# Loading the query and key rows of a head in six transfers that share a source partition, in place of twelve single ones

## The chip, the cores and the metric

The kernel runs on one core of one Trainium2 chip. The metric is device microseconds from start to end of one execution; the number given for a kernel is the median of several runs. The engines named below are TensorE (PE, matrix multiplication; PEld is its weight load), VectorE (DVE), ScalarE (ACT), GpSimd (POOL), SyncE (SP, which only starts transfers here and whose rows are marked SPq), and the 16 DMA engines that carry every transfer.

## The reference

The input is 32 images of 128 channels by 48 by 48 pixels. Two blocks follow one another, each added to its input.

```python
x = x + conv_block(group_norm(x))        # 1x1 conv, dynamic 3x3 conv, 1x1 conv
x = x + attention_block(group_norm(x))

# attention_block: 8 heads of 16 channels, windows of 8x8 pixels
qkv  = xf @ w_qkv.T + b_qkv
attn = einsum('bhxyqd,bhxykd->bhxyqk', q * scale, k9)   # k9: the 3x3 windows around
attn = softmax(where(vmask, attn, -1e9))
out  = einsum('bhxyqk,bhxykd->bhxyqd', attn, v9)
out  = out @ w_proj.T + b_proj
```

The change concerns only how queries and keys reach the place where the attention scores are computed.

## The kernel before, in words

One image is worked off in two units, one for each group `g` of four heads (`HG = 4`, head `j` of the group). The body of the program repeats for each image: first the scores of group 1, then those of group 0, while the convolution block of the next image, its queries, keys and values run beside them. A unit has 80 slots (20 score steps by 4 heads). The order inside a unit is written in tables: `PLAN` puts every side job (normalising, convolution pieces, queries and keys, values, projection) into a slot, and `MAX_AT` says how many of the next unit's row maximum steps stand in a slot (none in the first 12). The tables fix the order on each engine; the time is set by semaphores.

Queries and keys are computed in fp32, in six chunks of 384 columns, and each is split into three bf16 parts, high, middle and low (`split_h`, `split_m`, `split_l`), whose sum is the fp32 value. Partitions 0 to 63 of these tiles hold the queries of the group's four heads (16 partitions a head), partitions 64 to 127 the keys. A score is a matmul over 96 rows: six products of parts, each over 16 channels. `Q_PARTS = "hhhmml"` and `K_PARTS = "hmlhmh"` say which part of the queries stands against which part of the keys in each block of 16 rows of `q_rows` and `k_rows`. `load_rows` (L496 to L508) carries the parts there: for each of four heads, six blocks, one transfer for `q_rows` (L507) and one for `k_rows` (L508), so 48 transfers of 16 partitions by 2304 bf16 values, 72 KB each, in every unit. They are called a burst below.

SP starts all transfers of the program in one order. The burst of the next unit stands at the start of a unit; it waits until the three parts are complete and until the scores that read the old rows are done. Behind it on SP stand: in the unit of group 0, the store of the last third of an image (`store`, L529, `out<-x_old`); in the unit of group 1, the load of the next image but one (L493) and the eight transfers that copy values (`load_side_v`, L525).

Three places wait for these transfers:

- PE, at the first row maximum step of each head (`max_step`, a wait on `s_rows[j]`, the semaphore of one head).
- ACT, before it writes the first chunk of the next `split_h` (L924), because the burst still reads the old one.
- POOL, at the copy `x_old<-x_new` (L647), which waits for the store; behind it on POOL stand the additions `x_new` (L625) of the next image, for which ACT (`rest`, L936) and DVE (`bn`, L993) wait.

The matmuls of every kind are issued from one helper line, L687; the tile names tell them apart: `mxp` is a row maximum step, `score` a score step, `acc_a` and `acc_b` the outputs, `misc` the side jobs.

Of the kernel before, what the change touches and what calls it, by code (L numbers as in the profile page):

```python
# [31 lines left out]
BF16 = mybir.dt.bfloat16  # L32
# [6 lines left out]
HW = H * W  # L39
# [5 lines left out]
D = C // HEADS  # L45
# [5 lines left out]
HG = 4  # L51
SCALE = D ** -0.5


Q_PARTS = "hhhmml"
K_PARTS = "hmlhmh"
ROWS_QK = D * len(Q_PARTS)
ROWS_MAX = ROWS_QK
ROWS_MASK = ROWS_QK + 2
ROWS_ALL = ROWS_MASK + NW  # L60
# [66 lines left out]
def key_cols(c):  # L127

    lo, hi = max(c - 1, 0), min(c + 1, NW - 1)
    return lo, hi - lo + 1  # L130
# [165 lines left out]
def misc(part, it, piece):  # L296

    n = JOBS[part][piece]
    return it * PER_LOOP + n if part == "body" else n


def unit_of(piece, g, a):

    if piece[0] == "MT":
        return 2 * a + g + 1
    return 2 * (a + 1) + piece[1]


def build(nc, x, w_qkvT, b_qkv, w_projT, b_proj, wcT, bc, wkk, bkk, wckT, bck, b_ad, wfT, bf,
# [3 lines left out]
    with ExitStack() as ctx:  # L313
        def sb(name, shape, dt=FP32):
            return ctx.enter_context(nc.sbuf_tensor(name, shape, dt))
# [4 lines left out]
        def sem(name):  # L320
            return ctx.enter_context(nc.semaphore(name))


        q_rows = sb("q_rows", [128, HEADS, HW], BF16)
        k_rows = sb("k_rows", [128, HEADS, HW], BF16)

        split_h = sb("split_h", [128, HW], BF16)
        split_m = sb("split_m", [128, HW], BF16)
        split_l = sb("split_l", [128, HW], BF16)
        rest = [sb(f"rest{n}", [128, CHUNK]) for n in range(2)]  # L330
        v_tok = [sb(f"v_tok{n}", [128, N_VT, HEADS, D + 1]) for n in range(2)]
        probs = [sb(f"probs{n}", [128, HG, 512]) for n in range(2)]
# [84 lines left out]
        s_rows = [sem(f"head_rows_loaded{j}") for j in range(HG)]  # L417
# [28 lines left out]
        for r in range(4):  # L446
            part = slice(CM * r, CM * r + CM)
# [34 lines left out]
        def row_tokens(t, b, par, col, n):  # L482

            at = (b * NW + col) * PAIR + par
            return t[:, at:at + (n - 1) * PAIR + 2 * M - 1:2]
# [3 lines left out]
        def _(sp):  # L489
# [5 lines left out]
            def load_rows(u, g, first):  # L495

                n_split, n_read = (CHUNKS * (u + 1)), (START + N_EXP * (u - 1))
                sp.wait_ge(s_h, n_split)
                sp.wait_ge(s_m, n_split)
                sp.wait_ge(s_l, n_split)  # L500
                if not first:
                    sp.wait_ge(s_sc, n_read)
                part = {"h": split_h, "m": split_m, "l": split_l}
                for j in range(HG):
                    for r in range(len(Q_PARTS)):
                        rows = slice(D * r, D * r + D)
                        sp.dma_start(q_rows[rows, g * HG + j, :], part[Q_PARTS[r]][D * j:D * j + D, :]).then_inc(s_rows[j], 16)  # L507
                        sp.dma_start(k_rows[rows, g * HG + j, :], part[K_PARTS[r]][64 + D * j:64 + D * j + D, :]).then_inc(s_rows[j], 16)  # L508

            def load_max(u, g):  # L510

# [169 lines left out]
        def _(pe):  # L681
            def mm(o, lhsT, rhs, start=True, stop=True):

                m = lhsT.shape[-1]
                for c in range(0, m, TILE):
                    part = slice(c, min(c + TILE, m))
                    last = nc.tensor.matmul(o[part, :], lhsT[:, part], rhs, start=start, stop=stop, skip_group_check=True)  # L687
                return last
# [76 lines left out]
            def max_step(u, n, g):  # L765

                kind, j, b, cols = MAX_STEPS[n]
                slot = g * HG + j
                q, k = q_rows[0:ROWS_QK, slot, :], k_rows[0:ROWS_QK, slot, :]
                if n % (N_MAX // HG) == 0:  # L770
                    pe.wait_ge(s_rows[j], 16 * 2 * len(Q_PARTS) * (u + 1))
                if n >= MAX_BANKS:
                    pe.wait_ge(s_mr, N_MAX * u + n - MAX_BANKS + 1)
                t = mxp[n % MAX_BANKS]
                at = 0
                for c in cols:
                    lo, cnt = key_cols(c)
                    if kind == "pair":
                        w = cnt * PAIR
                        last = mm(t[:, at:at + w], q[:, (b * NW + c) * PAIR:(b * NW + c + 1) * PAIR],  # L780
                                  k[:, (b * NW + lo) * PAIR:(b * NW + lo) * PAIR + w])
                    else:
                        w = cnt * M
                        for half, (qb, qp, kb, kp) in enumerate(SIDE_SETS[b]):
                            last = mm(t[M * half:M * half + M, at:at + w], row_tokens(q, qb, qp, c, 1), row_tokens(k, kb, kp, lo, cnt))
                    at += w
                last.then_inc(s_mx, 1)
# [109 lines left out]
        def _(act):  # L897
            def piece(p, part, it, a, g, odd):
# [5 lines left out]
                n = misc(part, it, p)  # L904
                t = mp
                if kind == "QK" and p[2] == 0 and not (part == "first" and p[1] == 0):
                    for j in range(HG):
                        act.wait_ge(s_rows[j], 16 * 2 * len(Q_PARTS) * unit_of(p, g, a))
                if kind == "V" and p[2] == 0 and part != "first":
                    act.wait_ge(s_pv, START + N_STEPS * (unit_of(p, g, a) - 2))  # L910
                act.wait_ge(s_full, n)
# [324 lines left out]
```

## Time and profile before

| | |
|---|---|
| median of 3 runs | 5095.15 us (5086.41 to 5102.85) |
| the profiled execution's own time | 5128.09 us |
| its span, first to last instruction | 5126.3 us |
| PE busy | 4387.6 us, 86% |
| DVE busy | 3768.8 us, 74% |
| ACT busy | 3234.0 us, 63% |
| POOL busy | 1169.9 us, 23% |
| share of 16 DMA engines, main queue | 35.7% |
| mean granted TensorE clock | 0.944 |

Busy time is an average over stretches with different limits. What a transfer costs is read from the stretch in which something waits for it, so the rows below are mostly of one image, from 2031 to 2188 us of the span, beside totals over the whole execution. A number in square brackets behind a row of the timeline is the idle time of that engine ahead of it and what ended it. An idle engine that is not the one that ends the stretch costs nothing.

### The profile page before, as it was taken

What the parts mean: (1) busy time and instruction counts of PE and PEld (TensorE: products, weight loads), DVE (VectorE), ACT (ScalarE), POOL (GpSimd) and SP (SyncE); (2) the same over time, 40 slices, a digit from 0 to 9 for tenths busy, and PEclk for the clock granted to TensorE, in tenths of its full rate; (3) what the DMA queues carried; (4) which work ended last, traced back from release to release, by engine and by line L of the source; (5) the groups of instructions that cost most, each with busy time, mean ns of one, the idle gap of its engine ahead of it and who ended that gap; (6) DMA issues with size and microseconds to landing.
All of it is one profiled execution on the core that took longest, in us unless ns stands there. A gap on an engine that the chain in (4) does not pass through costs nothing.

```text
span 5126.3 us, 239128 instructions
## 1 busy us (share of the span) xinstructions
PE 4387.6 (86%) x107416; PEld 2607.2 (51%) x107416; DVE 3768.8 (74%) x8391; ACT 3234.0 (63%) x6689; POOL 1169.9 (23%) x1484
## 2 busy tenths in 40 slices
PE   5888888888888888888888888888888888888888
PEld 1455555555555555555555555555555555555554
DVE  3687777777777877777777778777777777787774
ACT  1566666666656666666666566666566666666666
POOL 1222222222222222222222222222222222222220
PEclk9899999999999999999999999999999999999999
DMA  2334333344343343333443433433334434334422
GB/s 53 52 71 84 65 68 64 63 77 81 61 73 59 65 84 68 65 65 62 78 78 62 74 57 67 84 69 65 65 60 79 81 59 74 59 65 84 74 51 46
DMA packets 185839, 347.72 MB, mean 68 GB/s; under 512 B 69376, under 2 KB 119168, under 8 KB 180720
## 3 DMA queue, kind: packets, MB, share of 16 engines
q1 hardware_dynamic: 184816, 332.42, 35.7%
q8 instruction: 844, 13.83, 1.1%
q14 instruction: 179, 1.47, 0.1%
HBM read 38.85 MB, written 37.75 MB: 15 GB/s over the span
## 4 chain that ended last, share of the span: by engine, by line
SPq 33%; PE 23%; DVE 22%; issue 5%; POOL 4%; DMA 4%; ACT 4%; ACTq 0%; POOLq 0%; DVEq 0%
SPq L507 17%; SPq L508 16%; DVE max_pair L1120 9%; PE misc L687 7%; PE mxp L687 7%; PE score L687 5%; PE acc_b L687 3%; DMA k_rows<-split_h 2%; DVE xn L1038 2%; DMA out<-x_old 2%; PE acc_a L687 2%; DVE rest L1085 2%; DVE bn L993 2%; DVE max_side L1120 2%; POOL split_l L630 2%
## 5 line engine op out<-in xcount | busy, mean ns | idle before, releaser
L958 ACT ACTIVATE probs<-score 128x512 f32<-128x512 f32 (+2 forms) x5120 | 2558.6, 533 | 925.6 <-PE score L687 867.3
L1120 DVE TENSOR_REDUCE max_pair<-mxp 128x1 f32<-128x384 f32 (+1 forms) x3840 | 1976.1, 571 | 931.6 <-PE mxp L687 918.0
L687 PE MATMUL score<-q_rows,k_rows 104*32 104x256 bf16 (+2 forms) x36864 | 1899.3, 276 | 258.4 <-ACT probs L958 204.0
L687 PE MATMUL mxp<-k_rows,q_rows 96*32 96x384 bf16 (+1 forms) x30720 | 1638.9, 295 | 265.6 <-DMA k_rows<-split_h 145.5
L687 PEld LDWEIGHTS score<-q_rows,k_rows 104*32 104x32 bf16 x36864 | 929.9, 98 | 1088.9 <-ACT probs L958 633.2
L687 PEld LDWEIGHTS mxp<-k_rows,q_rows 96*32 96x32 bf16 x30720 | 786.0, 98 | 672.8 <-DVE max_pair L1120 295.6
L687 PE MATMUL acc_a<-probs,v_tok 128*17 128x256 f32 (+4 forms) x15360 | 993.3, 341 | 18.5 <-DVE turned L1141 16.7
L687 PE MATMUL acc_b<-probs,v_tok 128*17 128x256 f32 (+2 forms) x8704 | 545.3, 324 | 0.1
L687 PEld LDWEIGHTS acc_a<-probs,v_tok 128*17 128x17 f32 x15360 | 431.2, 99 | 168.4 <-issue 64.4
L630 POOL TENSOR_TENSOR split_l<-rest,split_m 128x384 bf16<-128x384 f32 x384 | 355.2, 932 | 666.8 <-DVE split_m L1088 402.6
L924 ACT ACTIVATE split_h<-misc,qk_b 128x384 bf16<-128x384 f32 x384 | 223.3, 581 | 414.2 <-DMA k_rows<-split_h 222.6
L687 PE MATMUL misc<-xn,qk_w 128*32 128x384 f32 x3072 | 329.6, 503 | 77.4 <-DVE turned L1097 34.6
L638 POOL TENSOR_TENSOR divided<-turned,den 128x384 f32<-128x384 f32 x192 | 176.1, 917 | 951.6 <-DVE den L1144 951.6
L617 POOL TENSOR_TENSOR rest<-rest,split_h 128x384 f32<-128x384 f32 x192 | 176.1, 917 | 858.7 <-ACT rest L929 858.7
L1120 DVE TENSOR_REDUCE max_side<-mxp 128x2 f32<-128x384 f32 (+1 forms) x768 | 342.8, 500 | 1.6 <-PE mxp L687 1.4
L1120 DVE TENSOR_REDUCE max_set<-mxp 128x2 f32<-128x384 f32 (+1 forms) x768 | 343.1, 497 | 0.6 <-PE mxp L687 0.6
L687 PEld LDWEIGHTS acc_b<-probs,v_tok 128*17 128x17 f32 x8704 | 250.2, 103 | 158.6 <-issue 64.5
L625 POOL TENSOR_TENSOR x_new<-rest,x_in 128x288 f32<-128x288 f32 x256 | 202.8, 797 | 338.7 <-ACT rest L936 336.2
L993 DVE BATCH_NORM_STATS2 bn<-x_new 128x6 f32<-128x384 f32 x192 | 106.0, 552 | 145.8 <-POOL x_new L625 142.5
L917 ACT ACTIVATE f_rows<-misc,bc 96x384 f32<-96x384 f32 x192 | 111.1, 579 | 161.4 <-PE misc L687 155.8
L936 ACT ACTIVATE rest<-misc,bf_sb 128x288 f32<-128x288 f32 x256 | 128.4, 502 | 121.0 <-POOL x_new L625 62.5
L1139 DVE STREAM_TRANSPOSE turned<-acc_a 128x512 f32<-128x512 f32 x192 | 136.5, 711 | 86.5 <-PE acc_b L687 69.3
(78 smaller groups left out, 3042.6 us busy)
## 6 DMA issues: line engine op xcount, KB each, us to landing
q_rows<-split_h SPq DMA_DIRECT2D x768, 72.0 KB, 2.6
k_rows<-split_h SPq DMA_DIRECT2D x768, 72.0 KB, 2.6
x_in<-in_x SPq DMA_DIRECT2D x32, 1152.0 KB, 6.7
k_rows<-split_m SPq DMA_DIRECT2D x512, 72.0 KB, 2.6
q_rows<-split_m SPq DMA_DIRECT2D x512, 72.0 KB, 2.6
out<-x_old SPq DMA_DIRECT2D x96, 384.0 KB, 2.7
v_tok<-v_tok SPq DMA_DIRECT2D x256, 102.0 KB, 4.9
k_rows<-split_l SPq DMA_DIRECT2D x256, 72.0 KB, 2.6
```

What stands on the lines that cost most here:

```text
L507: sp.dma_start(q_rows[rows, g * HG + j, :], part[Q_PARTS[r]][D * j:D * j + D, :]).then_inc(s_rows[j], 16)
L508: sp.dma_start(k_rows[rows, g * HG + j, :], part[K_PARTS[r]][64 + D * j:64 + D * j + D, :]).then_inc(s_rows[j], 16)
L617: pool.tensor_tensor(rest[k % 2][:, :], rest[k % 2][:, :], split_h[:, cols], ALU.subtract).then_inc(s_rest, 1)
L625: pool.tensor_tensor(x_new[:, cols], rest[n % 2][:, 0:Y_COLS], x_in[:, cols], ALU.add).then_inc(s_new, 1)
L630: pool.tensor_tensor(split_l[:, cols], rest[k % 2][:, :], split_m[:, cols], ALU.subtract).then_inc(s_l, 1)
L638: pool.tensor_tensor(dst, blocks[:, :, 0:D], per_token, ALU.mult).then_inc(s_div, 1)
L687: last = nc.tensor.matmul(o[part, :], lhsT[:, part], rhs, start=start, stop=stop, skip_group_check=True)
L924: nc.scalar.activation(split_h[:, k * CHUNK:(k + 1) * CHUNK], t[:, 0:CHUNK], ACT.Identity, bias=qk_b[:, hg:hg + 1]).then_inc(s_h, 1)
L958: nc.scalar.activation(probs[s % 2][:, j, 0:w], score[n % 2][:, 0:w], ACT.Exp).then_inc(s_ex, 1)
L993: last = nc.vector.bn_stats(bn6[:, k, :], src[:, k * CHUNK:(k + 1) * CHUNK])
L1120: nc.vector.tensor_reduce(dst, src, AX.X, ALU.max, negate=True).then_inc(s_mr, 1)
L1139: nc.vector.transpose(turned[:, cuts[0]], acc[0][:, 0:A_COLS * PAIR])
```

## The change

The three parts become one tile, `split[128, 3, 2304]`, with the old names as views of its three planes. The rows of a head are grouped differently. `ROW_BLOCKS` lists three blocks: the high part of the keys against high, middle and low of the queries (48 rows); the middle part of the keys against high and middle of the queries (32 rows); the low part of the keys against the high part of the queries (16 rows). Inside a block the parts of one channel stand in neighbouring rows. One transfer brings all query rows of a block, since the parts of a channel lie side by side in its partition; another brings the key rows, reading the same row two or three times. The six products are the same, and so are the 96 rows and their bytes.

```diff
-Q_PARTS = "hhhmml"
-K_PARTS = "hmlhmh"
-ROWS_QK = D * len(Q_PARTS)
+ROW_BLOCKS = [(0, 3, 0), (48, 2, 1), (80, 1, 2)]
+ROWS_QK = D * 6
+LOADS_HEAD = 2 * len(ROW_BLOCKS)
...
-        split_h = sb("split_h", [128, HW], BF16)
-        split_m = sb("split_m", [128, HW], BF16)
-        split_l = sb("split_l", [128, HW], BF16)
+        split = sb("split", [128, 3, HW], BF16)
+        split_h, split_m, split_l = split[:, 0, :], split[:, 1, :], split[:, 2, :]
...
-                part = {"h": split_h, "m": split_m, "l": split_l}
                 for j in range(HG):
-                    for r in range(len(Q_PARTS)):
-                        rows = slice(D * r, D * r + D)
-                        sp.dma_start(q_rows[rows, g * HG + j, :], part[Q_PARTS[r]][D * j:D * j + D, :]).then_inc(s_rows[j], 16)
-                        sp.dma_start(k_rows[rows, g * HG + j, :], part[K_PARTS[r]][64 + D * j:64 + D * j + D, :]).then_inc(s_rows[j], 16)
+                    q_from, k_from = slice(D * j, D * j + D), slice(64 + D * j, 64 + D * j + D)
+                    for row, n, k_part in ROW_BLOCKS:
+                        rows = slice(row, row + n * D)
+                        q_src = split[q_from, 0:n, :]
+                        k_src = split[k_from, k_part, :].unsqueeze(1).to_broadcast([D, n, HW])
+                        sp.dma_start(q_rows[rows, g * HG + j, :], q_src).then_inc(s_rows[j], 16)
+                        sp.dma_start(k_rows[rows, g * HG + j, :], k_src).then_inc(s_rows[j], 16)
```

The two waits on `s_rows[j]` (on PE and on ACT) count 6 transfers a head (`LOADS_HEAD`) where they counted 12. The tables of slots are untouched, and the orders on PE, DVE, ACT and POOL are the same.

What SP issues for the first head of a burst before the change. A name is destination and source, then the destination's partitions and elements; the brackets hold the semaphores waited for.

```order
L507 DMA q_rows<-split_h 16x2304 [waits split_l_ready,scores_ready,split_m_ready,split_h_ready]
L508 DMA k_rows<-split_h 16x2304
L507 DMA q_rows<-split_h 16x2304
L508 DMA k_rows<-split_m 16x2304
L507 DMA q_rows<-split_h 16x2304
L508 DMA k_rows<-split_l 16x2304
L507 DMA q_rows<-split_m 16x2304
L508 DMA k_rows<-split_h 16x2304
L507 DMA q_rows<-split_m 16x2304
L508 DMA k_rows<-split_m 16x2304
L507 DMA q_rows<-split_l 16x2304
L508 DMA k_rows<-split_h 16x2304
```

The same head after the change (the line numbers are one higher).

```order
L508 DMA q_rows<-split 48x1x2304 [waits split_l_ready,scores_ready,split_m_ready,split_h_ready]
L509 DMA k_rows<-split 48x1x2304
L508 DMA q_rows<-split 32x1x2304
L509 DMA k_rows<-split 32x1x2304
L508 DMA q_rows<-split 16x2304
L509 DMA k_rows<-split 16x2304
```

Twelve transfers of 16 rows became two of 48, two of 32 and two of 16. The wait ahead of the first is unchanged.

On SP, the end of a burst in the unit of group 0 and the store behind it, before the change:

```order
L507 DMA q_rows<-split_m 16x2304
L508 DMA k_rows<-split_m 16x2304
L507 DMA q_rows<-split_l 16x2304
L508 DMA k_rows<-split_h 16x2304
L529 DMA out<-x_old 128x768 [waits misc_taken]
```

And after it:

```order
L509 DMA k_rows<-split 32x1x2304
L508 DMA q_rows<-split 16x2304
L509 DMA k_rows<-split 16x2304
L530 DMA out<-x_old 128x768 [waits misc_taken]
L516 DMA q_rows<-side_hl 1x72x128 [waits row_max_split]
```

The store keeps its place behind the burst; 24 transfers stand ahead of it where 48 stood.

## Rows read from the trace of the kernel before

**Rows 1.** The page: the chain that ended last, shares by engine
```profile
SPq 33%; PE 23%; DVE 22%; issue 5%; POOL 4%; DMA 4%; ACT 4%; ACTq 0%; POOLq 0%; DVEq 0%
```

**Rows 2.** Waits, whole span: who waited for whom, total us, times, longest us
```profile
POOL x_old L647 <- DMA out<-x_old: 343.9, 30, 34.0
...
ACT split_h L924 <- DMA k_rows<-split_h: 222.6, 31, 9.2
...
PE mxp L687 <- DMA k_rows<-split_h: 145.5, 62, 4.2
...
DVE bn L993 <- POOL x_new L625: 142.5, 36, 33.4
```

**Rows 3.** Timeline of SP, one burst in group 0's unit: start, us, instruction
```profile
2031.23 0.61 SPq L507 DMA_DIRECT2D q_rows<-split_h  x1
2031.89 0.59 SPq L508 DMA_DIRECT2D k_rows<-split_h  x1
...
2038.21 0.89 SPq L508 DMA_DIRECT2D k_rows<-split_h  x1
...
2042.94 1.38 SPq L507 DMA_DIRECT2D q_rows<-split_m  x1
...
2064.97 0.59 SPq L508 DMA_DIRECT2D k_rows<-split_h  x1
2065.60 0.78 SPq L529 DMA_DIRECT2D out<-x_old  x1
```

**Rows 4.** The page, DMA issues: tiles, count, KB each, median us to landing
```profile
q_rows<-split_h SPq DMA_DIRECT2D x768, 72.0 KB, 2.6
```

**Rows 5.** Timeline of one image: rows ended by a store or a burst
```profile
2068.68 2.19 POOL L647 TENSOR_SCALAR x_old<-x_new,p_b 128x2304 f32<-128x2304 f32 x1 [11.99 <-DMA out<-x_old]
...
2071.84 0.50 ACT L936 ACTIVATE rest<-misc,bf_sb 128x288 f32<-128x288 f32 x1 [3.46 <-POOL x_new L625]
...
2072.52 0.56 DVE L993 BATCH_NORM_STATS2 bn<-x_new 128x6 f32<-128x384 f32 x1 [4.76 <-POOL x_new L625]
...
2073.73 0.51 PE L687 MATMUL mxp<-k_rows,q_rows 96*32 96x384 bf16 x4 [4.74 <-DVE max_pair L1120]
...
2125.25 0.73 PE L687 MATMUL mxp<-k_rows,q_rows 96*32 96x256 bf16 x16 [2.01 <-DMA k_rows<-split_h]
...
2152.14 0.58 ACT L924 ACTIVATE split_h<-misc,qk_b 128x384 bf16<-128x384 f32 x1 [8.39 <-DMA k_rows<-split_h]
...
2153.73 0.62 PE L687 MATMUL score<-q_rows,k_rows 104*32 104x256 bf16 x8 [6.69 <-ACT probs L958]
```

**Rows 6.** Windows of one image: stretch, engines' busy us, clock, DMA share, GB/s
```profile
2031.20:2068.40 37.20, 34.33 (x828) 20.64 (x832) 28.56 (x62) 24.05 (x48) 6.53 (x13) 1.00 0.68 119
2068.40:2079.40 11.00, 6.26 (x100) 3.47 (x96) 4.62 (x9) 2.68 (x6) 5.27 (x5) 0.69 0.01 2
2079.40:2114.10 34.70, 31.51 (x806) 18.37 (x798) 30.76 (x71) 25.01 (x55) 11.27 (x13) 1.00 0.02 4
2114.10:2143.70 29.60, 26.21 (x744) 17.12 (x744) 18.50 (x40) 20.58 (x41) 1.68 (x2) 1.00 0.63 98
2143.70:2158.70 15.00, 8.27 (x184) 4.81 (x176) 6.74 (x16) 4.24 (x10) 1.83 (x2) 0.77 0.83 181
2158.70:2188.10 29.40, 27.76 (x723) 16.39 (x716) 28.45 (x69) 24.38 (x54) 9.90 (x11) 1.00 0.06 21
sum 156.90, PE 134.33 PEld 80.80 DVE 117.62 ACT 100.95 POOL 36.46; mean PE 22.39 PEld 13.47 DVE 19.60 ACT 16.82 POOL 6.08
```

**Rows 7.** Windows of one microsecond behind a burst, columns as in rows 6
```profile
2153.00:2154.00 1.00, 0.27 (x8) 0.22 (x12) 0.00 (x0) 1.00 (x3) 0.74 (x1) 0.50 1.08 387
```

**Rows 8.** Issue time on SP by tile: ns min/median/max, first and last start
```profile
L525 SPq DMA_DIRECT2D v_tok<-v_tok x256: 600/646/1514, 124.7 to 4965.1; - x128
L529 SPq DMA_DIRECT2D out<-x_old x96: 333/344/1663, 300.4 to 5123.6; - x96
L508 SPq DMA_DIRECT2D k_rows<-split_h x768: 521/590/2157, 91.8 to 5032.3; - x192
```

## What the change was predicted to do

> **What bounds the kernel now.** I read the chain of waits first, then the totals of the waits, then one image in the timeline and in windows. A third of the chain that ended last is SP issuing transfers [rows 1], although PE is the busiest engine. The totals say who stands still for them [rows 2]: POOL waits for the store 30 times, 343.9/30 = 11.5 us each; ACT waits for the key rows 31 times, 222.6/31 = 7.2 us; PE waits for a head's rows 62 times, 145.5/62 = 2.35 us. With 32 images of two units each, these are one store, one overwrite of `split_h` and two first heads per image.
>
> The timeline shows why. SP issues a burst of 48 transfers from 2031.23 to 2065.56 us, 34.3 us, and only then the store [rows 3]. One issue and the gap behind it take 0.633 us (from 2031.23 over 48 rows, without the longer ones); 48 of them would be 30.4 us, so longer issues such as those of 0.89 and 1.38 us add 13%. A transfer lands 2.6 us after its issue [rows 4], so the last head is there 33.7 + 2.6 = 36.3 us after the burst began and the first 11 x 0.633 + 2.6 = 9.6 us after.
>
> I name three places by what the delay does there [rows 5].
> A: POOL stands 11.99 us until the store has landed, then makes its copy and the additions; ACT stands 3.46 us, DVE 4.76 us and PE 4.74 us behind it.
> B: ACT stands 8.39 us before it may overwrite `split_h`, PE 6.69 us behind ACT.
> C: PE stands 2.01 us for the first head's rows.
> After the waits in A and B the granted clock of PE falls to 0.69 and 0.77 in the mean of the stretch [rows 6]; in one microsecond at B it is 0.50, which is 1.2 in place of 2.4 GHz [rows 7]. PE is then busy without getting far, so the stretch costs more than its idle time.
>
> **The change part by part.** *Issue.* 24 transfers stand where 48 did, the bytes are the same. The trace has no transfer from 16 partitions into 48. The bounds of its issue come from the nearest rows: 0.344 us for a store of 128 partitions, 0.646 us for a copy from 64 partitions in 3 pieces each, 0.590 us for a row transfer now [rows 8]. More rows in a transfer do not lengthen its issue there, so I keep 0.633 us with the gap: 24 x 0.633 = 15.2 us, and 17.2 us with 13% for the long ones.
>
> *Data.* A burst carries 48 x 73.7 KB = 3.54 MB. Two rows of windows lie in bursts: 119 GB/s at a DMA share of 0.68 (with one store in it) and 98 GB/s at 0.63 [rows 6]. At these rates a burst is 29.7 or 36.1 us, so if transfers of 16 source partitions cannot go faster than they have been seen to, nothing is gained. That is the lower bound of the gain. The upper one is that data follow the issue: 3.54 MB in 17.2 us is 206 GB/s, less than the 387 GB/s seen where values and an image are loaded [rows 7]. Between them I take the rate at which the engines would be busy throughout: 98/0.63 = 156 GB/s, so 22.7 us. I take it because the share of 0.63 leaves a third of the engines' time free while landing stays at 2.6 us, and because 119/0.68 = 175 GB/s lies near it. With about 2 us for the last landing (2.6 less the 0.6 us of its data), the last head arrives after 24.7 us in place of 36.3, 11.6 us sooner; the first head after 12 x 73.7 KB / 156 GB/s = 5.7, so 7.7 us in place of 9.6.
>
> The Trainium skill speaks against this. Its page "SBUF — State Buffer", section "Door 1: The DMA port swizzle (why `[64,N]` ≈ `[32,N]`)", says that the partitions of a transfer decide how many of 16 ports it reaches, 4 for partitions 0 to 15, and gives 104 GB/s for such a transfer. Every query or key source here is such a band of 16 partitions, and at 104 GB/s a burst would stay at 34.0 us (an estimate from that page). Queries lie in partitions 0 to 63 and keys in 64 to 127, which by that section are different ports, so the two could overlap; the row of 119 GB/s is already above one band's rate.
>
> *Place A.* The store is issued some 17 us after the burst's start and lands behind its data, near 2057 us, when POOL begins to wait for it (2068.68 - 11.99 = 2056.69). The copy of 2.19 us is done near 2060, long before ACT came to stand (2071.84 - 3.46 = 2068.38) [rows 5]. What is left to the stretch is its work: 100 matmuls in 11.00 us, where the next stretch does 806 in 34.70 us, 23.2 a microsecond [rows 6]. 100/23.2 = 4.3 us, so 6.7 us go.
>
> *Place B.* The rows are there 11.6 us sooner and ACT waits 8.39 us for them, so the wait ends. 184 matmuls at 23.2 are 7.9 us in place of 15.00, so 7.1 us go.
>
> *Place C.* Each first head is 1.9 us sooner, of a wait of 2.35 us in the mean. Twice per image 3.8 us; I take 3.5, since some waits are shorter than that.
>
> The image shown waits longer than the mean: 4.76 us against 142.5/36 = 4.0 at A on DVE, 8.39 against 7.2 at B. I take off 0.8 and 1.2. An image gives 6.7 + 7.1 + 3.5 - 2.0 = 15.3 us, and 31 images 474 us; the first burst gives some 2 us more. Of the profiled execution's 5128 us 4652 remain. Its median is 5095.15/5128.09 = 0.9936 of that, which makes 4622; I say 4620 us.
>
> *What is late next.* The image shown would take 156.9 - 15.3 = 141.6 us. The stretch after A keeps PE busy 31.51/34.70 = 91%, so the 4.3 + 7.9 us left of A and B hold 11.1 us of PE in place of 6.26 + 8.27; of the 134.33 us in the sum 130.9 stay, 92%. DVE has 117.62 us, 83%, but 28.45 of 29.40 us in the last stretch, so it holds that one [rows 6]. I see no further gain there. One tile in place of three changes no instruction of an engine, and I cost it at nothing: its three planes are written and read by the same instructions as before.
>
> **The rivals.**
> 1. *The bands of 16 partitions hold the rate down, and more so in a row.* Now an engine reads one row and then one from the other half; after the change three rows of one partition come one after another, and all engines read the same band meanwhile. Going for it: the rate in bursts was never above 119 GB/s in a window of 30 us [rows 6]. Against it: landing shows no growing queue [rows 4], and a third of the engines' time was free. At 98 GB/s a burst takes 36.1 + 2 = 38.1 us, 1.8 more than now, which A and B pay in each of 31 images: 112 us. A first head takes 9.0 + 2 - 9.6 = 1.4 us longer, 62 times: 87 us. That is 5128 + 199 = 5327, or 5290 us on the median's scale. It decides from below 3.54 MB/34.3 us = 103 GB/s, where a burst lasts as long as now. By the page's own 104 GB/s (0.9 us more on each first head, 56 us) the time would be about 5150.
> 2. *A part of the gain only.* At 119 GB/s a burst takes 29.7 + 2 = 31.7 us, 4.6 sooner. B keeps 3.8 us of its 8.39, A keeps some 2 us since POOL has slack, the first heads gain nothing (7.4 + 2 = 9.4). That is about 4.6 us at B, 4.7 at A, 9.3 in all, 288 us for 31 images: about 4810. A wait that takes the place of these on DVE, which is near full in two stretches, would end alike. Against it: the DMA share of 0.63.
> 3. *The transfers are hidden anyway,* and the three waits only move. Against it speak the idle PE in rows 5 and the low clock behind it; then no change, 5095.
> 4. *Data follow the issue.* The burst takes 17.2 us, the waits at C go too (4.7 in place of 3.5 us), and PE rises to 95%: 20 us an image, 620 us, 4508 or 4480 on the median's scale.
>
> **How the numbers follow.** Forecast with rival 4 at its lower end, 4450 to 4740: 0.66. Below 4450: 0.03. Part of the gain, 4740 to 5080: 0.16. Within 0.3% (5080 to 5110; 0.3% is about what a measurement of this kernel tells from no change): 0.04. Slower, rival 1: 0.11. The range that should hold 8 in 10 is 4450 to 5080; the likeliest case alone has 4450 to 4740. Faster 0.85, same 0.04, slower 0.11.
>
> **What would show it.** Right: SP's part of the chain falls from 33% to below 15%; POOL's wait for the store falls from 343.9 to under 100 us and ACT's for the rows from 222.6 to under 30; the burst's issue takes 15 to 20 us; the DMA share in bursts is above 0.85; the mean clock rises above 0.97. Wrong: issues of about 1.2 us or more, which would mean that rows and not transfers cost issue time; landing of 5 us and more that grows along the burst with a rate still near 110 GB/s, which would be rival 1; waits gone but the time hardly moved, which would be DVE or PE.

## The result, and the profile after

The changed kernel takes 4648.57 us in the median (4645.85 to 4653.87), the kernel before beside it 5099.0 us (5086.41 to 5119.14). The ratio is 0.9115, with a 95% interval of 0.9083 to 0.9146: 8.9% faster. The profiled execution took 4653.87 us, 474.2 us less than the 5128.09 us of before.

The page of the changed kernel: span, busy time by engine, the main queue, the chain that ended last by engine, and two of the lines on issues (destination and source, count, KB each, median us to landing):

```profile
span 4652.1 us, 237592 instructions
PE 4248.7 (91%) x107416; PEld 2567.9 (55%) x107416; DVE 3763.1 (81%) x8391; ACT 3231.1 (69%) x6689; POOL 1175.1 (25%) x1484
q1 hardware_dynamic: 160240, 332.32, 35.6%
PE 45%; DVE 31%; ACT 7%; issue 5%; SPq 4%; DMA 3%; POOL 2%; ACTq 0%; DVEq 0%; POOLq 0%
q_rows<-split SPq DMA_DIRECT2D x256, 216.0 KB, 4.2
q_rows<-split SPq DMA_DIRECT2D x256, 72.0 KB, 3.2
```

The bytes of the main queue are what they were, and so is the share of the DMA engines (35.6% against 35.7%). SP's part of the chain is 4% where it was 33% [rows 1]; PE and DVE now hold 76% of it. Landing takes longer than the 2.6 us of before [rows 4].

The waits of the changed kernel over the whole span (who, for whom, total us, times, longest us):

```profile
POOL x_old L648 <- DMA out<-x_old: 133.1, 30, 24.2
...
DVE bn L994 <- POOL x_new L626: 41.5, 6, 33.5
...
PE score L688 <- issue: 25.6, 24, 2.8
PE mxp L688 <- issue: 24.0, 23, 2.5
PE mxp L688 <- DMA k_rows<-split: 12.0, 26, 1.7
PE acc_b L688 <- issue: 7.8, 6, 2.7
PE misc L688 <- issue: 5.7, 8, 2.3
PE acc_a L688 <- issue: 4.9, 7, 1.2
```

Against [rows 2]: ACT's wait for the key rows, 222.6 us before, has no row any more. PE's wait for a head's rows fell from 145.5 to 12.0 us. POOL still waits for the store, but 133.1 us in place of 343.9, and DVE's wait behind POOL fell from 142.5 to 41.5 us, of which 33.5 us are one wait at the start. Five rows are new: PE stands with "issue" as the cause 68.0 us in all (25.6 + 24.0 + 7.8 + 5.7 + 4.9), where the trace of before has no such row for PE.

The burst of group 0 in one image, SP's timeline (start, us, instruction):

```profile
2001.71 0.68 SPq L508 DMA_DIRECT2D q_rows<-split  x1
2002.43 0.63 SPq L509 DMA_DIRECT2D k_rows<-split  x1
2003.10 1.42 SPq L508 DMA_DIRECT2D q_rows<-split  x1
2004.57 1.55 SPq L509 DMA_DIRECT2D k_rows<-split  x1
...
2024.80 0.85 SPq L509 DMA_DIRECT2D k_rows<-split  x1
2025.69 0.58 SPq L530 DMA_DIRECT2D out<-x_old  x1
```

The store stands 24.0 us behind the first transfer; before it was 34.4 us [rows 3]. The issues are not of one length: in this burst the third and the fourth transfer of each head take 1.35 to 1.56 us.

One image in windows, cut at the starts and ends of the two bursts (columns as in [rows 6]):

```profile
2001.70:2027.00 25.30, 23.98 (x572) 14.38 (x576) 20.35 (x44) 17.88 (x36) 6.53 (x13) 1.00 0.86 160
2027.00:2075.50 48.50, 45.37 (x1162) 26.93 (x1158) 43.50 (x98) 33.78 (x72) 16.66 (x18) 1.00 0.04 11
2075.50:2101.00 25.50, 23.09 (x668) 15.50 (x672) 15.20 (x34) 17.88 (x36) 1.68 (x2) 1.00 0.80 136
2101.00:2141.60 40.60, 38.27 (x996) 23.32 (x991) 38.67 (x91) 31.30 (x67) 11.97 (x14) 1.00 0.26 71
sum 139.90, PE 130.72 PEld 80.13 DVE 117.72 ACT 100.84 POOL 36.84; mean PE 32.68 PEld 20.03 DVE 29.43 ACT 25.21 POOL 9.21
```

An image takes 139.9 us where it took 156.90 [rows 6]. PE is idle for 9.2 us of it (139.90 - 130.72), before 22.6. The granted clock is 1.00 in every stretch, so the two stretches at 0.69 and 0.77 are gone with the waits ahead of them, and PE's own busy time with it, from 134.33 to 130.72 us. All transfers in the two burst windows move 160 and 136 GB/s, before 119 and 98. The windows of group 0's unit hold bytes of stores too; by the packets of 4608 bytes, which are those of the rows, the rows alone move 140 and 133 GB/s, before 95 and 94.

### The profile page after: what moved, and what is told of

It is laid out like the page before. It is cut to its first block, busy times and chain, and to the rows that moved or that the text cites. A ratio compares the mean times of both kernels' runs of the same rounds, so it can differ in the third digit from the quotient of the medians.

```text
span 4652.1 us, 237592 instructions
## 1 busy us (share of the span) xinstructions
PE 4248.7 (91%) x107416; PEld 2567.9 (55%) x107416; DVE 3763.1 (81%) x8391; ACT 3231.1 (69%) x6689; POOL 1175.1 (25%) x1484
## 3 DMA queue, kind: packets, MB, share of 16 engines
q1 hardware_dynamic: 160240, 332.32, 35.6%
## 4 chain that ended last, share of the span: by engine, by line
PE 45%; DVE 31%; ACT 7%; issue 5%; SPq 4%; DMA 3%; POOL 2%; ACTq 0%; DVEq 0%; POOLq 0%
DVE max_pair L1121 15%; PE misc L688 13%; PE mxp L688 13%; PE score L688 10%; PE acc_a L688 5%; PE acc_b L688 4%; ACT probs L959 3%; DVE max_side L1121 3%; DVE xn L1039 2%; DVE max_set L1121 2%; DMA k_rows<-split 2%; SPq L508 2%; DVE rest L1086 2%; DVE bn L994 2%; SPq L509 1%
## 5 line engine op out<-in xcount | busy, mean ns | idle before, releaser
L688 PE MATMUL score<-q_rows,k_rows 104*32 104x256 bf16 (+2 forms) x36864 | 1878.6, 271 | 115.9 <-ACT probs L959 36.9
L688 PE MATMUL mxp<-k_rows,q_rows 96*32 96x384 bf16 (+1 forms) x30720 | 1594.0, 286 | 60.4 <-issue 24.0
L688 PE MATMUL acc_a<-probs,v_tok 128*17 128x256 f32 (+4 forms) x15360 | 974.0, 335 | 16.3 <-DVE turned L1142 8.5
L631 POOL TENSOR_TENSOR split<-rest,split 128x384 bf16<-128x384 f32 x384 | 355.7, 933 | 704.6 <-DVE split L1089 402.5
L688 PE MATMUL acc_b<-probs,v_tok 128*17 128x256 f32 (+2 forms) x8704 | 503.8, 301 | 8.0 <-issue 7.8
L925 ACT ACTIVATE split<-misc,qk_b 128x384 bf16<-128x384 f32 x384 | 223.3, 581 | 218.4 <-PE misc L688 211.3
L1121 DVE TENSOR_REDUCE max_side<-mxp 128x2 f32<-128x384 f32 (+1 forms) x768 | 343.9, 502 | 15.0 <-PE mxp L688 14.7
L618 POOL TENSOR_TENSOR rest<-rest,split 128x384 f32<-128x384 f32 x192 | 176.5, 919 | 651.5 <-ACT rest L930 651.5
L1086 DVE SCALAR_TENSOR_TENSOR rest<-misc,qk_b,split 128x384 f32<-128x384 f32 x192 | 118.2, 616 | 83.1 <-ACT split L925 80.0
L688 PE MATMUL misc<-v_w,xn 128*32 128x128 f32 x4608 | 163.1, 278 | 19.8 <-ACT v_tok L941 13.1
L688 PE MATMUL misc<-att,p_w 128*32 128x384 f32 x1536 | 168.1, 494 | 13.2 <-DVE turned L1098 7.7
```

What stands on the lines that cost most here:

```text
L618: pool.tensor_tensor(rest[k % 2][:, :], rest[k % 2][:, :], split_h[:, cols], ALU.subtract).then_inc(s_rest, 1)
L631: pool.tensor_tensor(split_l[:, cols], rest[k % 2][:, :], split_m[:, cols], ALU.subtract).then_inc(s_l, 1)
L925: nc.scalar.activation(split_h[:, k * CHUNK:(k + 1) * CHUNK], t[:, 0:CHUNK], ACT.Identity, bias=qk_b[:, hg:hg + 1]).then_inc(s_h, 1)
L1086: nc.vector.scalar_tensor_tensor(out=rest[k % 2][:, :], in0=t[:, 0:CHUNK], scalar=qk_b[:, hg:hg + 1], in1=split_h[:, cols], op0=ALU.add, o ...
L1121: nc.vector.tensor_reduce(dst, src, AX.X, ALU.max, negate=True).then_inc(s_mr, 1)
```

## The experiments

The kernel before was run beside each of these on the same chip; the ratios are to it.

**Two heads grouped, two not.** In each of two kernels two of the four heads have the changed transfers and two the old ones, so a burst has 36 transfers. `SINGLE_HEADS` is (2, 3) in the first kernel and (0, 1) in the second.

```diff
                 for j in range(HG):
...
+                    if j in SINGLE_HEADS:
+                        for r in range(len(Q_PARTS)):
...
+                        continue
```

The waits on PE and ACT count the transfers of each head accordingly.

> Heads 0 and 1 of a burst load in six grouped transfers, heads 2 and 3 in twelve single ones: 36 transfers, the same bytes, computation unchanged. Theory (the time hangs on when the burst ends and when its first head lands): the burst lasts half of 24.0 and half of 34.3 us, some 29 us; the first head lands as in the changed kernel, so place C stays cured, while B keeps some 2 us of ACT's wait and A some 4 us, since POOL had under 1 us of slack left in the changed kernel. 4650 + 31 x 6.5 = 4850 us, 4780 to 4920. Rival (the number of transfers counts, each costing the same wherever it stands): 4649 + (5099 - 4649)/2 = 4874, and the same for the opposite order of heads. Rival (only the first head's arrival counts): as the changed kernel, 4650.

> The opposite order: heads 0 and 1 single, heads 2 and 3 grouped, again 36 transfers. Theory: the burst ends at the same time as with the grouped heads first, some 29 us, so A and B are alike, but the first head lands 9.6 us after the burst's start as before the change, and place C comes back with 62 waits of up to 2.35 us: 4850 + 130 = 4980 us, 4900 to 5030; PE's wait for key rows rises from 12 us to above 100. Rival (each transfer costs the same wherever it stands): the same time as with the grouped heads first. Rival (only the first head counts): 5099.

Grouped first: 4820.13 us, ratio 0.9417 (0.9388 to 0.9446). Grouped last: 4831.07 us, ratio 0.9435 (0.9407 to 0.9464). The time of the first came out as expected, but not its wait at B: ACT waits 161.4/31 = 5.2 us an image there, where some 2 were expected. The second is far better than its theory allowed. The waits, first of the kernel with the grouped heads first:

```profile
POOL x_old L656 <- DMA out<-x_old: 280.2, 28, 29.1
...
ACT split L933 <- DMA k_rows<-split: 161.4, 31, 7.0
...
PE mxp L696 <- DMA k_rows<-split: 16.1, 27, 1.6
```

and of the kernel with the grouped heads last:

```profile
POOL x_old L656 <- DMA out<-x_old: 189.1, 30, 29.3
...
PE mxp L696 <- DMA k_rows<-split: 147.2, 63, 4.1
...
ACT split L933 <- DMA k_rows<-split: 54.8, 20, 5.5
...
PE score L696 <- issue: 24.2, 17, 4.1
```

The same time is waited in different places. With the first heads early, place C is empty (16.1 us) and A and B keep most of theirs; with the first heads late, C keeps its 147.2 us in full and A and B shrink. The two times differ by 0.2%, which the intervals do not tell from nothing. So the waits stand in series ahead of one event, the end of the burst: who has waited at C comes later to A and B and waits less there. The burst ends at nearly the same time in both: from the first issue to the last landing it takes 32.4 us and 32.0 us in the median of 64 bursts, against 37.1 us before and 26.8 us in the changed kernel. The equality of the times is not exact bookkeeping, though: PE stands for "issue" 44.5 us in the second kernel (24.2 us is its largest row) and 3.4 us in the first, so a loss of another kind stands on one side. Taking these 41 us off, a late first head would look no worse at all.

The rival that counts transfers also forecast equal times, but half-way between the two kernels, at 4874 us. On 5099 us the ratios are 4802 and 4811 us: about two thirds of the gain came with about half of the shortening. Why more than half came was not tried.

**Half of the rows.** The kernel before, where from the third unit on the second half of each head's transfers is left out. A burst has 24 single transfers and half the bytes. Half of the rows then stay those of the first image.

```diff
-                    for r in range(len(Q_PARTS)):
+                    for r in range(len(Q_PARTS) if u < 2 else len(Q_PARTS) // 2):
```

The waits on PE and ACT count the transfers accordingly.

> The kernel before, with 24 single transfers in a burst from the third unit on: the last three of six row blocks keep the rows of the first image, so half of the bytes are left out. Theory: the burst is then 24 x 0.633 us and the long issues, 17 us, seven us shorter than in the changed kernel, and since hardly a wait on rows was left there (12 us on PE, none on ACT) the time is that of the changed kernel less those: 4625 to 4650 us. Rival (row traffic itself slows the engines, or the longer landing of the grouped transfers still costs): 4560 or less. Rival (the copies of three rows from one partition gain something beyond the shorter burst): above 4680.

4548.71 us, ratio 0.8886 (0.8864 to 0.8908). This is 2.3 points below the changed kernel's 0.9115, with intervals apart, so the expectation of 4625 to 4650 us missed, and the rival of 4560 us or less came out: with half the bytes there was more to be had than the change got. Both kernels start 24 transfers in a burst, so the number of transfers alone does not set the time; the burst lasts 20.0 us here, to the last landing, and 26.8 us in the changed kernel. At the median of before of 5099 us the distance is 117 us. The page's busy times and two of PE's rows say where most of it is:

```profile
PE 4211.2 (93%) x107416; PEld 2531.4 (56%) x107416; DVE 3753.0 (83%) x8391; ACT 3228.0 (71%) x6689; POOL 1175.4 (26%) x1484
...
PE mxp L692 <- DMA k_rows<-split_h: 2.3, 1, 2.3
PE mxp L692 <- issue: 2.2, 4, 0.6
```

PE's "issue" is 6.8 us over all tiles here (2.2 is its largest row) and 68.0 in the changed kernel, its wait for rows 2.3 and 12.0: 71 us. PE's busy time is 37.5 us less (4211.2 against 4248.7), at a granted clock of 0.991 against 0.992. The two profiled spans lie 104.5 us apart (4652.1 less 4547.6), so these rows hold nearly all of it. What lengthens PE's busy time in the changed kernel was not tried.

**The store on a queue of its own.** The kernel before, where in the body ACT starts the store of the last third, so that it no longer stands behind the burst on SP. This takes away place A alone.

```diff
-                    if p[0] == "P" and p[2] == 1:
+                    if p[0] == "P" and p[2] == 1 and not (part == "body" and g == 0):
...
+            def store_last_band(a, part, it):
+                b = BANDS - 1
+                wait_taken(act, part, it, ("P", b, 1))
+                act.dma_start(out_v[bass.ds(a, 1), :, b * BAND:(b + 1) * BAND].rearrange("a c n -> c (a n)"),
+                              x_old[:, b * BAND:(b + 1) * BAND]).then_inc(s_out, 16)
```

> The kernel before, but ACT starts the store of the last third of an image, in place of SP behind the burst (30 images). The burst stays at 48 single transfers, computation unchanged. Theory: place A goes alone, 6.7 less 0.8 us an image: 5099 - 30 x 5.9 = 4922 us, 4880 to 4970; POOL's wait for the store falls from 344 us to under 60, the waits of ACT and PE for rows stay at 223 and 146 us or grow a little. Rival (the waits only move: what A gives is waited for at B, since the burst of the next unit is bound elsewhere): 5060 or more. Rival (A carries most of the gain, with the low clock behind it): below 4850.

4978.89 us, ratio 0.9724 (0.9695 to 0.9752). On 5099 us that is 141 us less, 4.7 us for each of the 30 images that the edit touches. Its waits:

```profile
ACT split_h L924 <- DMA k_rows<-split_h: 213.3, 31, 8.7
...
PE mxp L687 <- DMA k_rows<-split_h: 146.3, 62, 3.7
...
POOL x_old L647 <- DMA out<-x_old: 74.1, 28, 35.8
...
DVE bn L1001 <- POOL x_new L625: 41.5, 6, 33.5
```

A is gone (DVE's wait behind POOL is down to 41.5 us, as in the changed kernel), while B and C are as they were. POOL's wait for the store is 74.1 us, where under 60 were expected. A is a place with its own price: the store stands behind the burst of group 0's unit, while B waits for the burst of group 1's.

**The transfers alone.** A kernel of transfers and nothing else, from a tile `split` of 128 partitions by 3 planes; nothing of the reference is computed. It runs ten series, each ended by a wait for its last landing, and all ten three times.

```diff
+            for again in range(3):
+                for n, phase in enumerate(phases):
+                    for dst, src in phase:
+                        sp.dma_start(dst, src).then_inc(done[n], 16)
+                    sp.wait_ge(done[n], 16 * len(phase) * (again + 1))
```

> Transfers alone, nothing of the reference computed: ten bursts in a row, three times, each waited for before the next; then a constant is stored to the output. The bursts: 48 single transfers; the 24 grouped ones; the 24 grouped ones cut to 16 columns; then 16 transfers of 32 rows (2.36 MB) from one band of 16 partitions (0 to 15, two parts each), from bands 0 and 32 in turn, from bands 0 and 16 in turn, from bands 0 and 64 in turn, from 32 partitions (one part each), from 32 partitions into one band of 16; last 4 transfers of 128 partitions (2.36 MB). Theory (all engines of a transfer share the few ports of its band, queries and keys overlap in part): one band 22 us at some 105 GB/s, bands 0 and 32 the same, bands 0 and 16 and bands 0 and 64 clearly faster (13 to 18 us), 32 partitions 10 to 13 us, bound by issue at 16 x 0.633, into one band 22 us, 128 partitions 6 to 8 us; 48 single 33 to 36 us, grouped 23 to 26 us, cut to 16 columns 15 to 18 us. Rival (an engine needs 0.45 us for a row of 4608 bytes, whatever the band): all five of the 32-row bursts and the one into one band near 14.5 + 2 us. Rival (SP's issue sets it, long issues come from elsewhere): every burst at 0.63 to 0.72 us a transfer, the grouped one 17 us alone, and the cut one as long as the grouped one.

Windows of this kernel, one series each, in its second round. No engine works but SP, so behind the length come two columns of zero busy time, the clock, the DMA share and GB/s. In order: the 48 single transfers of a burst; the 24 grouped ones; the same 24 with 16 columns only; 16 transfers of 144 KB from one band of 16 partitions; from bands at 0 and 32 by turns; at 0 and 16; at 0 and 64; 16 transfers from 32 partitions into 32; 16 from 32 partitions into 16; 4 from 128 partitions into 128.

```profile
207.70:240.09 32.39, 0.00 (x0) 0.00 (x0) 1.00 0.71 110
240.09:265.56 25.47, 0.00 (x0) 0.00 (x0) 1.00 0.79 139
265.56:281.82 16.26, 0.00 (x0) 0.00 (x0) 1.00 0.03 2
281.82:306.89 25.07, 0.00 (x0) 0.00 (x0) 1.00 0.90 94
306.89:332.21 25.32, 0.00 (x0) 0.00 (x0) 1.00 0.89 93
332.21:346.78 14.57, 0.00 (x0) 0.00 (x0) 1.00 0.79 163
346.78:361.62 14.84, 0.00 (x0) 0.00 (x0) 1.00 0.82 159
361.62:373.73 12.11, 0.00 (x0) 0.00 (x0) 1.00 0.83 195
373.73:397.04 23.31, 0.00 (x0) 0.00 (x0) 1.00 0.91 101
397.04:404.48 7.44, 0.00 (x0) 0.00 (x0) 1.00 0.79 317
```

Nearly all series came out as the theory said; one band took 25 us where 22 were expected, and the 48 single transfers 32.4 us where 33 to 36 were. Neither rival fits: one had one band near 16.5 us, the other the grouped burst at 17 us. Three things follow. The issue of 24 transfers costs 16.26 us with hardly any bytes and 25.47 us with all of them: the grouped burst is held by its data, the single one (48 issues in 32.39 us, at a DMA share of 0.71) by SP. Then, the rate belongs to the band of partitions that is read: 94 GB/s from one band, 93 when a second band 32 partitions higher joins it, 163 and 159 when it is 16 or 64 higher. The same holds for the side that is written, with 101 GB/s into 16 partitions. The Trainium skill, "SBUF — State Buffer", section "Door 1: The DMA port swizzle (why `[64,N]` ≈ `[32,N]`)", says just this, that partitions 32 apart share a port and those 16 or 64 apart do not, and the measured rates agree. Last, since queries lie in one half and keys in the other, a burst is not bound to one band, but neither does it get the 159 GB/s of two: it gets 139.

**Orders of the transfers alone.** The same kernel with seven orders of the 24 grouped transfers: by head, by block, two heads mixed, keys one block behind the queries, and so on. Nothing of the reference is computed.

```diff
+            [t for j in range(HG) for b in range(3) for t in (q(j, b), k(j, b))],
...
+            [t for pr in pairs for b in range(3) for j in pr for t in (q(j, b), k(j, b))],
...
+            [t for b in range(3) for j in range(HG) for t in (q(j, b), k(j, b))],
```

> Transfers alone, nothing of the reference computed: the 24 grouped transfers of a burst in seven orders, three times, then a constant stored to the output. Orders: 1 as in the changed kernel; 2 the key blocks rotated by one against the query blocks; 3 heads 0 and 1, then 2 and 3, block by block; 4 the same with rotated key blocks; 5 all four heads block by block; 6 pairs of heads with query and key blocks mixed; 7 as in 1, smallest block first. Theory (the ports of the source bands set the pace, and a band of queries, one of keys and those of the neighbouring head are four different sets): 1 takes 25.4 us again, the orders that mix heads (3, 4, 6) 18 to 21 us, near the 15.2 us of issue and the last landing; 2 and 7 stay within 2 us of 1; 5 is between. Rival (the destination's ports count as much, and queries and keys of one block go to the same rows): 2 and 4 gain 3 us or more, 3 gains nothing. Rival (an order changes nothing, since the engines run in step through whatever is queued): all seven within 1 us.

All seven lie between 24.3 and 25.3 us in the second round. The first, by head, and the third, two heads mixed:

```profile
184.70:209.94 25.24, 0.00 (x0) 0.00 (x0) 1.00 0.80 140
...
235.23:259.56 24.33, 0.00 (x0) 0.00 (x0) 1.00 0.81 146
```

Mixing the heads does not help: the theory of 18 to 21 us missed, and the rival by which an order changes nothing, all within 1 us, came out. What holds 24 grouped transfers at 140 to 146 GB/s in every order stays open.

**The values later.** In the changed kernel 65 of the 68 us of PE's new "issue" gaps lie in the unit of group 1, and 28 us lie 32 to 36 us behind the burst's start, where the load of the next image and the eight transfers of values follow the burst. In one such place the timeline of the changed kernel shows:

```profile
2100.59 0.59 SPq L492 DMA_DIRECT2D x_in<-in_x  x1
2101.22 7.52 SPq L526 DMA_DIRECT2D v_tok<-v_tok  x8
...
2109.80 0.83 PE L688 MATMUL acc_b<-probs,v_tok 128*17 128x256 f32 x11 [0.71 <-issue]
```

The DMA queues of the same kernel from 2105 to 2110 us (packets, MB, share of the engines):

```profile
q1 hardware_dynamic: 1567, 0.96, 91.2%
q8 instruction: 1, 0.02, 1.7%
```

The second queue is one of instructions by the profile's name for it; I read its packets of 16 KB as pieces of the engines' code. One such piece came while the main queue kept the engines 91% busy. Of the 68 gaps 65, with 67.5 of the 68.0 us, end 1.2 to 1.8 us after the end of such a piece. With 844 pieces in 4652 us, one every 5.5 us, chance would put about one gap in nine there. The theory is that PE's code comes late because it waits behind data. To test it, the value transfers were moved from slot 31 to slot 60 of that unit, behind a store, away from the burst and the image; the changed kernel was run once more beside it, and the same edit was made in the kernel before.

```diff
-                    if p == ("V", 0, V_STEPS - 1):
-                        load_side_v(a + 1, 1 - odd, part, it)
...
+                    if p == ("P", 0, 1) and part in ("body", "close") and g == 1:
+                        load_side_v(a + 1, 1 - odd, part, it)
```

> The changed kernel once more, on the chip of the two that follow, to compare them with: 0.9115 of the kernel before, 0.908 to 0.915, by every theory.

> The changed kernel, but SP starts the eight copies of values behind the first store of an image (slot 60 of the unit of group 1) in place of slot 31, where they follow the burst and the image load; the next unit needs them only from its fifth score step on. Computation unchanged. Theory (what the shorter burst does not give, against the kernel with half of the rows, is mostly PE standing without code: each of the 55 longer gaps of PE that end on nothing the profile shows ends 1.2 to 1.8 us behind a 16 KB code transfer, 28 of their 66 us stand 32 to 36 us behind the start of group 1's burst, where the copies and the image load run): PE's waits marked issue fall from 68 to 30 to 40 us, and 25 to 45 us go: 0.903 to 0.907 of the kernel before. Rival (those gaps are covered by slack of the other engines, since DVE holds that stretch): within 0.2% of the changed kernel. Rival (the copies collide with something worse where they are put, such as the maximum rows at slot 72): slower than the changed kernel.

> The kernel before with the same copies started later. Theory (PE waits at place B for the rows while the image load and the copies begin, so code arrives meanwhile; the trace of before has no wait of PE marked issue): no change, 0.997 to 1.003 of the kernel before. Rival (fewer transfers behind the burst speed its last rows up): 0.98 to 0.99.

The changed kernel again: 4650.46 us, ratio 0.9131 (0.911 to 0.9152). With the values later: 4619.98 us, ratio 0.9064 (0.9045 to 0.9083), 0.7% under it, and so faster than both kernels. The same edit in the kernel before: 5097.92 us, ratio 1.0006 (0.9993 to 1.002), nothing. PE's rows with the values later:

```profile
PE mxp L688 <- DMA k_rows<-split: 20.8, 31, 1.8
PE mxp L688 <- issue: 15.4, 22, 1.6
PE score L688 <- issue: 13.7, 17, 2.1
```

"issue" is 42.5 us over all tiles, a little above the 30 to 40 expected, where the changed kernel run beside it has 71.2 us; the gaps that end 32 to 36 us behind the burst's start fell from 32.1 us to 4.2. The 28.7 us that PE no longer stands are about the 30.5 us that the kernel gained, and the kernel before, which had no such gaps, gained nothing by the same edit. (Other rows moved a little too: PE's wait for rows rose from 12.7 to 20.8 us, its busy time fell from 4238.3 to 4228.5 us.) That the gaps at 32 to 36 us come from the value transfers standing there is shown by this. The two kernels of 36 transfers fit the reading that dense transfers make such gaps: 44.5 us of "issue" where the burst ends with the grouped heads, 3.4 us where it ends with the single ones. That it is the code that comes late rests on the pieces in the trace, not on a run: the pieces themselves take no longer (1.02 us in the median, before 1.07), and when one was asked for stands in no row.

**The store too.** The kernel with the values later, with the store of the last third started by ACT as above, and that kernel once more beside it.

> The kernel e8_values_later with one edit: in the body the store of the last third of an image is started by ACT, not by SP, so that it stands on a queue of its own beside the loads of that burst. In the changed kernel and in e8 POOL still waits some 130 us in all for that store. Theory: this waiting is slack, since behind POOL's copy neither ACT nor DVE waits any more, and taking it away gives nothing: ratio to the kernel before 0.904 to 0.909, as e8. Rival 1: it still stands on the path and is part of the 90 us that separate e8 from the kernel with half the rows: 0.895 to 0.902. Rival 2: what ACT spends on starting and holding the store costs more than it gives: above 0.910.

> e8_values_later once more, beside e10 on the same chip: ratio to the kernel before 0.904 to 0.909 by every theory; it is there for the difference to e10, which is 0 +- 0.3% by the theory and 0.5% or more by either rival.

4618.95 us, ratio 0.9035 (0.9016 to 0.9054), and 4626.38 us, ratio 0.9056 (0.9033 to 0.908). The difference of 0.2% lies within the intervals, a little below the range that the theory gave. POOL's wait for the store is 104.6 us with it and 129.3 without, so the edit takes only 25 us of the wait away and tests little. That the rest is slack, or nearly so, is seen in who waits behind POOL: DVE 41.5 us, as in the kernel before without place A, and ACT has no such row in the changed kernel, where the trace of before has 62.5 us of ACT (`rest`, L936) behind `x_new`.

## Why the prediction was right, and where it was not

On the profiled execution's own scale 4652 us were forecast and 4653.87 came; the image took 139.9 us where 141.6 were worked out, and its PE time 130.72 where 130.9 were. The median was put at 4620 us and is 4648.57: the factor 0.9936 between the two, taken over from before, is 0.9989 after. Rival 1, the slower side, did not come about: the rows of a burst move 140 and 133 GB/s, above the 103 from which it would have decided. That a shorter burst ends the waits was right. But that the sum came out to 2 us is in good part luck, since it hides steps that missed.

*Issue: the step failed.* It was taken as 24 x 0.633 us, 15 to 20 us with long ones, whatever the data do. It is 24.0 us: SP is held back by the data, mostly at the third and fourth transfer of a head. The short series shows that the 0.633 us themselves were right (24 issues and the last landing in 16.26 us with hardly any bytes).

*Data: near in size, not shown in mechanism.* 22.7 us plus 2 were forecast for the last head, 11.6 us sooner than before. The 24 transfers take 25.5 us alone; in the kernel the last one is issued 23.1 us behind the first (2024.80 less 2001.71), and in the median of all bursts the last landing comes 26.8 us after the burst's start, 10.3 us sooner than the 37.1 of before. The first head lands after 8.4 us in place of 10.9, 2.5 us sooner where 1.9 were forecast. The 156 GB/s were to come from engines busy throughout. The grouped burst alone moves 139 GB/s at a share of 0.79; in the kernel the share of above 0.85 held in one burst (0.86) and not in the other (0.80). So it is not that the engines are busy throughout; what sets the rate stays open. The neighbouring figure of 175 GB/s does not support it either: the window of 119 GB/s holds the bytes of two stores (0.79 MB of its 4.43), not of one. The 104 GB/s of one band, which the prediction took from the Trainium skill ("SBUF — State Buffer", section "Door 1: The DMA port swizzle (why `[64,N]` ≈ `[32,N]`)"), did not decide: one band alone moves 94 GB/s, not far from it, but the queries and keys of a burst come from the two halves of the partitions, and two bands 64 apart move 159, an overlap that the prediction allowed for.

*Place A: oversized.* It was put at 6.7 us in the image shown and 5.9 after the correction; alone it is worth 4.7 us an image. POOL's wait for the store was to fall below 100 us and is 133.1, because the burst ends later than the step on issue had it: the store starts 24.2 us behind the burst's start in the median, and in the kernel with half of the rows, where it starts after 20.2 us, the wait is 18.3 us in all. What is left of it costs next to nothing, since behind the copy POOL is still ahead of what needs it (DVE's and ACT's rows above).

*Place B: the wait went, as forecast.* ACT's 222.6 us are gone.

*Place C: the wait went, but its price was wrong.* 145.5 us became 12.0. I had priced it at 3.5 us an image, some 108 us in all, beside B. The two kernels with half the heads differ by 131 us in just this wait and by 11 us in time. A first head that comes earlier by itself mainly makes POOL, ACT and PE wait longer at A and B. The prices of B and C hold together only, not each by itself: if A is worth in the changed kernel what it is worth alone, which no run tried, 474 less 141 us leaves 333 us for both, 10.7 an image, where 5.9 and 3.5 had been put down, and the new wait below is already taken off.

*What is late next: missed.* The prediction saw no further wait, only engines near full. It is 68 us of PE standing with no cause that its own instructions show, and the half-row kernel puts 117 us between the changed kernel and one with fewer bytes. Some 61 of these 68 us are gone where the bytes are fewer. In the sum the misses cancel. A gave some 42 us less than put down (141 against 31 x 5.9 = 183), and B and C together gave 42 us more (333 against 31 x 9.4 = 291), with the new loss of about 2 us an image (61/31) already inside. Nothing in the prediction made these equal.

The clock (0.992, forecast above 0.97) and SP's share of the chain (4%, forecast below 15%) came as said.

## What to carry to other kernels

When several engines wait for one burst of transfers, read the waits as one series that ends with the burst: the row with the largest total is where the delay shows, and its total is no price until the other places are gone too. Fewer transfers help as long as the issuing engine is the limit; the next limit is the data, and transfers alone, from the same partitions, show its rate (94 GB/s from one band, 159 from two that are 64 apart, 139 for this burst). Where the transfers then run densely, spread what else uses the DMA engines, since a load that cost nothing before can now cost PE time. Here moving eight transfers by 29 slots gave 0.7% more in the changed kernel and nothing in the one before.

## What the runs showed of the hardware that I had not expected

- An issue on SP is about 0.59 us for 16 to 48 rows in the series cut to 16 columns, and goes to 1.4 to 1.7 us in the grouped burst with all its data. In the series from one source band 13 of the 16 issues took 1.3 us or more, 1.4 us in the median; in the series into one destination band (101 GB/s) they ended after 10.1 of 23.3 us, so there SP was not held back.
- The single issues of 0.89 to 1.38 us in the bursts of the kernel before [rows 3] do not occur among the 48 transfers alone: each took 0.59 us there, 30.5 us in all, against 34.3 us in the kernel. What lengthens them in the kernel was not tried.
- The profile counts packets of an instruction queue (16 KB, 844 of them in the span) among the work of the 16 DMA engines that carry the data, and PE's "issue" gaps follow on them: none before, 68.0 us in 68 waits after, with the same bytes moved in less time.
